# Zero matmuls ahead of each convolution stage's first unit, and re-cut edges of a quantising stage, on Trainium2

## The edit

Four things are done. (1) Before the first unit of each convolution stage TensorE multiplies zeros by zeros into the accumulators of that unit, 5 rounds of 8 matmuls in the first stage and 6 in the last; the first convolution then adds to them instead of starting afresh. (2) In the first chunk of the quantising stage the product of channel 1 with channel 0 is neither made nor summed, but copied from the product of channel 0 with channel 1. (3) The last chunk goes through rounding, miss, square and sum in quarters instead of halves, and its last stores are split between two queues. (4) The fit loads of the last stage's first four units are issued by ScalarE's queue instead of SyncE's, and the seam copies of the first unit follow its own input tile, ahead of the second unit's.

```diff
-def conv(pe, begun, weights, k, ps, first, second):
+def start_from_zero(pe, zeros, ps, rounds):
+
+    for n in range(rounds):
+        for a in range(2):
+            for c in range(4):
+                pe.matmul(ps[32 * c:32 * c + 32, a, :], zeros[64 * a:64 * a + 64, 0, 0:PAIR],
+                          zeros[64 * a:64 * a + 64, 0, :], start=n == 0, stop=False)
+
+
+def conv(pe, begun, weights, k, ps, first, second, begin=True):
...
-                                 start=kw == 0, stop=kw == 2)
+                                 start=begin and kw == 0, stop=kw == 2)
...
             pe.wait_ge(ready, N_READY)
+            start_from_zero(pe, zeros, ps[0], 5)
...
-                    conv(pe, begun, weights, 0, ps[0], x_seam[:, slot, :, :], x_rows[:, slot, :, :]) \
+                    conv(pe, begun, weights, 0, ps[0], x_seam[:, slot, :, :], x_rows[:, slot, :, :], at > 0) \
...
+    QUARTERS = tuple(slice(2 * CC * k, 2 * CC * (k + 1)) for k in range(BLK // 2))
...
+        def parts(n):
+
+            return QUARTERS if n == LAST else HALVES
...
 
-        def store(eng, n, ks):
+        def store(eng, n, ks, halves=range(2)):
 
             dst = rr[:, :, :].rearrange("i (p c r) w -> i p c r w", p=2, c=C)
-            for half in range(2):
+            for half in halves:
                 for k in ks:
                     eng.dma_start(block_rows(dst, k // 2, k % 2)[:, CC * n:CC * (n + 1), WH * half:WH * (half + 1)],
...
-                for half, part in enumerate(HALVES):
-                    if (n, half) == (LAST, 1):
+                for k, part in enumerate(parts(n)):
+                    if (n, k) == (LAST, 3):
                         break
-                    pool.wait_ge(fit_rounded, 2 * n + 1 + half)
+                    pool.wait_ge(fit_rounded, 2 * n + 1 + k)
...
-                        pool.wait_ge(loss_summed, 2 * n - 1 + half)
+                        pool.wait_ge(loss_summed, 2 * n - 1 + (k // 2 if n == LAST else k))
...
             chunks(step)
             sp.wait_ge(kept, LAST + 1)
             store(sp, LAST, (0, 1))
+            sp.wait_ge(kept, LAST + 2)
+            store(sp, LAST, (2, 3), (0,))
...
-            def square(n, half, part):
-                if (n, half) == (LAST, 1):
+            def square(n, k):
+                part = parts(n)[k]
+                if (n, k) == (LAST, 3):
                     act.wait_ge(last_miss_ready, 1)
                 else:
-                    act.wait_ge(miss_ready, 2 * n + 1 + half)
+                    act.wait_ge(miss_ready, 2 * n + 1 + k)
                 nc.scalar.activation(miss[:, part, :], miss[:, part, :], ACT.Square).then_inc(squared, 1)
 
-            def round_fit(n, r, half, part):
-                act.wait_ge(fit_ready, 2 * n + 1 + half)
+            def round_fit(n, r, k):
+                part = parts(n)[k]
+                act.wait_ge(fit_ready, 2 * n + 1 + k)
                 affine(fit[:, r, part, :], inv, magic).then_inc(fit_scaled, 1)
-                act.wait_ge(fit_scaled, 2 * n + 1 + half)
+                act.wait_ge(fit_scaled, 2 * n + 1 + k)
                 affine(fit[:, r, part, :], lsb, magic_lsb).then_inc(fit_rounded, 1)
...
-                round_fit(n, r, 0, HALVES[0])
...
-                round_fit(n, r, 1, HALVES[1])
-                square(n, 0, HALVES[0])
+                round_fit(n, r, 1)
+                square(n, 0)
                 if n + 2 < NCH:
                     quantise_raw(n + 2)
-                square(n, 1, HALVES[1])
+                square(n, 1)
+                if n == LAST:
+                    round_fit(n, r, 2)
+                    round_fit(n, r, 3)
+                    square(n, 2)
+                    square(n, 3)
...
             act.wait_ge(kept, LAST + 2)
-            store(act, LAST, (2, 3))
+            store(act, LAST, (2, 3), (1,))
...
-                for a in range(2):
-                    pe.wait_ge(prod_ready[a], n + 1)
-                    add_rows(sums[a], prod[a], range(BLK), ident[:, :]).then_inc(summed, 1)
-
-            def sum_loss(n, half):
-                pe.wait_ge(squared, 2 * n + 1 + half)
-                if half == 0 and n >= 1:
+                pe.wait_ge(prod_ready[0], n + 1)
+                add_rows(sums[0], prod[0], range(BLK), ident[:, :]).then_inc(summed, 1)
+                pe.wait_ge(prod_ready[1], n + 1)
+                if n >= 1:
+                    add_rows(sums[1], prod[1], range(BLK), ident[:, :]).then_inc(summed, 1)
+                else:
+                    for r in range(BLK):
+                        last = pe.matmul(sums[1][:, 1, :], ident[:, :], prod[1][:, CC * r + 1, :],
+                                         start=r == 0, stop=r == BLK - 1)
+                    last.then_inc(summed, 1)
+
+            def sum_loss(n, k):
+                pe.wait_ge(squared, 2 * n + 1 + k)
+                if k == 0 and n >= 1:
                     pe.wait_ge(kept, n)
-                add_rows(sums[3], miss, ROW_HALVES[half], ident[:, :]).then_inc(loss_summed, 1)
+                part = parts(n)[k]
+                add_rows(sums[3], miss, range(part.start // CC, part.stop // CC), ident[:, :]).then_inc(loss_summed, 1)
...
-            sum_loss(NCH - 1, 1)
+            for k in range(1, 4):
+                sum_loss(LAST, k)
...
             def first_products():
 
                 for a in range(2):
+                    own = rows(base[:, :, :])[:, :, a:, :]
                     given = rows(base[:, :, :])[:, :, a:a + 1, :]
-                    v.tensor_tensor(rows(prod[a][:, :, :]), rows(base[:, :, :]),
-                                    given.broadcast_to([128, BLK, CC, WH]), ALU.mult).then_inc(prod_ready[a], 1)
+                    v.tensor_tensor(rows(prod[a][:, :, :])[:, :, a:, :], own,
+                                    given.broadcast_to([128, BLK, CC - a, WH]), ALU.mult).then_inc(prod_ready[a], 1)
...
-                    v.tensor_reduce(mom[:, a, :, :].rearrange("p c b -> p (c b)"),
-                                    sums[a][:, :, :].rearrange("p c (b k) -> p (c b) k", k=BLK), AX.X, ALU.add) \
+                    c = 1 if (n, a) == (0, 1) else 0
+                    v.tensor_reduce(mom[:, a, c:, :].rearrange("p c b -> p (c b)"),
+                                    sums[a][:, c:, :].rearrange("p c (b k) -> p (c b) k", k=BLK), AX.X, ALU.add) \
                         .then_inc(mom_ready, 1)
                 dve.wait_ge(mom_ready, 3 * n + 3)
                 if n == 0:
+                    then(v.tensor_copy(mom[:, 1, 0, :], mom[:, 0, 1, :]))
...
-                dve.wait_ge(loss_summed, 2 * n + 2)
+                dve.wait_ge(loss_summed, 2 * n + len(parts(n)))
...
-                last.then_inc(fit_ready, 1)
+                    if n == LAST or k % 4 == 2:
+                        last.then_inc(fit_ready, 1)
...
-            dve.wait_ge(fit_rounded, 2 * NCH)
-            v.tensor_tensor(miss[:, HALVES[1], :], d[:, LAST % 3, HALVES[1], :].bitcast(F32),
-                            fit[:, LAST % 3, HALVES[1], :], ALU.subtract).then_inc(last_miss_ready, 1)
+            dve.wait_ge(fit_rounded, 2 * LAST + 4)
+            v.tensor_tensor(miss[:, QUARTERS[3], :], d[:, LAST % 3, QUARTERS[3], :].bitcast(F32),
+                            fit[:, LAST % 3, QUARTERS[3], :], ALU.subtract).then_inc(last_miss_ready, 1)
             select(LAST, LAST % 3)
...
                 sp.dma_start(left[:, slot, :, MIDDLE], x2[bass.ds(n - g, 1), :, :, :]).then_inc(tile_in[slot], 16)
                 for u in range(2):
-                    sp.dma_start(fit[64 * u:64 * u + 64, slot, 0, :], rr[bass.ds(n - UNITS * g, 1), :, :]) \
-                        .then_inc(tile_in[slot], 16)
+                    if at >= XR:
+                        sp.dma_start(fit[64 * u:64 * u + 64, slot, 0, :], rr[bass.ds(n - UNITS * g, 1), :, :]) \
+                            .then_inc(tile_in[slot], 16)
...
         def _(pe):
             pe.wait_ge(ready, N_READY)
+            start_from_zero(pe, zeros, ps[0][0], 6)
...
-                    conv(pe, begun, weights, K, ps[0][at % 2], x_seam[:, at % XR, :, :], x_rows[:, at % LR, :, :]) \
-                        .then_inc(conv_done[0], 1)
+                    conv(pe, begun, weights, K, ps[0][at % 2], x_seam[:, at % XR, :, :], x_rows[:, at % LR, :, :],
+                         at > 0).then_inc(conv_done[0], 1)
...
         def _(act):
+            for n in range(XR):
+                for u in range(2):
+                    act.dma_start(fit[64 * u:64 * u + 64, n, 0, :], rr[n:n + 1, :, :]).then_inc(tile_in[n], 16)
             act.wait_ge(ready, N_READY)
...
             for n in range(2):
                 layer_input(n, n, lambda d: 0)
-            for n in range(2):
                 even_seam(n, n)
```

More of the change, by code:

```diff
@@ L590, in step @@
             def step(n, r):
-                round_fit(n, r, 0, HALVES[0])
+                round_fit(n, r, 0)
                 if n + 2 < NCH:
                     scale_raw(n + 2)
```

(10 more changed lines are left out.)

## The program it belongs to

```python
def block(x, w1, b1, w2, b2):               # layers 0, 1 and 3
    return conv3x3(relu(conv3x3(x, w1, b1)), w2, b2) + x

def layer2(x):
    x_left = pad(x[..., :W - 1], left by 1)
    xc = x - x_left
    In_max = abs(xc).max()
    x1 = part_quant1(xc, In_max, 8)          # round(x / lsb) * lsb
    # for each 8x8 block of image 0: a1, a2 are channels 0 and 1
    a_base = [a1, a2, 1]
    flat = (max(a1) - min(a1) < 1e-6) & (max(a2) - min(a2) < 1e-6)
    ATA = a_base @ a_base.T                  # eye(3) where det == 0
    p = inv(ATA) @ a_base @ d                # least squares, each channel
    r1 = part_quant1(a_base.T @ p, In_max, 8)
    loss_sum = ((d1 - r1) ** 2).sum(-1)
    rr = where(loss_sum <= 10.0, r1, d1); rr = where(flat, d1, rr)
    return rr + x_left
```

## Where the time went without the edit

| what | value |
|---|---|
| time, median of 3 runs | 4384.72 us (4383.74 to 4385.03) |
| the profiled execution's own time | 4388.98 us |
| its span in the trace | 4387.3 us |
| TensorE (PE) busy | 4209.1 us, 96% |
| VectorE (DVE) busy | 3602.9 us, 82% |
| GpSimd (POOL) busy | 2534.4 us, 58% |
| ScalarE (ACT) busy | 2342.2 us, 53% |
| mean granted TensorE clock | 0.983 |

### One profiled run, no edit

The page is one execution under the profiler, slowest core; times in us unless marked ns, Lnnn a source line. Parts: engine busy times, 40 slices in busy tenths (PEclk is TensorE's granted clock), DMA queues, the critical chain, the costliest instruction groups (busy, mean ns, idle before and its releaser), DMA issues. The chain is left out here.

```text
span 4387.3 us, 183640 instructions
## 1 busy us (share of the span) xinstructions
PE 4209.1 (96%) x74466; PEld 1950.2 (44%) x74466; DVE 3602.9 (82%) x4260; ACT 2342.2 (53%) x2130; POOL 2534.4 (58%) x3375
## 2 busy tenths in 40 slices
PE   8999999999999999999999997774999999999998
PEld 3445556666654333334445543331533334443333
DVE  5777777777777777777777776996999999999998
ACT  4555555555555555555555543563666666666665
POOL 3444444444434444444444441882999998999998
PEclk9999999999999999999999998897999999999999
DMA  5555555555555655555555553445777777777776
GB/s 141 169 165 164 168 164 165 167 163 167 166 160 167 167 153 153 150 155 153 151 155 152 151 150 89 93 110 160 252 251 252 253 251 247 253 251 250 254 251 199
DMA packets 440104, 793.36 MB, mean 181 GB/s; under 512 B 103088, under 2 KB 135856, under 8 KB 439984
## 3 DMA queue, kind: packets, MB, share of 16 engines
q1 hardware_dynamic: 323504, 520.64, 38.8%
q0 software_dynamic: 114816, 269.16, 21.8%
q10 hardware_dynamic: 1664, 1.84, 0.1%
HBM read 352.92 MB, written 301.99 MB: 149 GB/s over the span
## 5 line engine op out<-in xcount | busy, mean ns | idle before, releaser
L85 PE MATMUL ps<-h_rows,weights 64*32 64x512 f32 x12288 | 1444.4, 591 | 9.4 <-DVE h_seam L369 8.9
L85 PE MATMUL ps<-h_seam,weights 64*32 64x512 f32 x12288 | 1447.1, 591 | 0.0
L886 POOL DMA_DIRECT2D out<-ow_b x2040 | 1217.1, 603 | 140.8 <-issue 73.7
L369 DVE COPY h_seam<-h_rows 32x1024 f32<-32x1024 f32 x1032 | 707.1, 685 | 605.9 <-ACT h_rows L333 589.8
L238 POOL TENSOR_TENSOR dw<-ow 128x1024 f32<-128x1024 f32 x256 | 483.9, 1890 | 1221.6 <-DVE ow L386 1221.6
L333 ACT ACTIVATE h_rows<-ps,bias_t 128x1024 f32<-128x1024 f32 x508 | 566.3, 1115 | 822.6 <-PE ps L85 799.4
L251 POOL DMA_DIRECT2D x_seam<-x_rows x1030 | 635.8, 623 | 351.5 <-DMA x_rows<-x_in 327.7
L85 PEld LDWEIGHTS ps<-h_rows,weights 64*32 64x32 f32 x12288 | 499.7, 106 | 593.4 <-issue 580.2
L85 PE MATMUL ps_b<-x_seam_b,weights 64*32 64x512 f32 x6192 | 726.6, 590 | 28.0 <-DVE x_seam_b L1027 28.0
L85 PE MATMUL ps<-x_seam,weights 64*32 64x512 f32 x6192 | 730.2, 592 | 21.2 <-DMA x_seam<-x_rows 13.8
L85 PE MATMUL ps<-x_rows,weights 64*32 64x512 f32 x6192 | 731.5, 592 | 0.0
(11 more groups left out here) (112 smaller groups left out, 5686.7 us busy)
## 6 DMA issues: line engine op xcount, KB each, us to landing
x_seam<-x_rows POOLq DMA_DIRECT2D x1030, 128.0 KB, 2.8
layer_rows<-ow SPq DMA_DIRECT2D x256, 512.0 KB, 3.2
left<-layer_rows SPq DMA_DIRECT2D x256, 512.0 KB, 4.1
out<-ow_b POOLq DMA_DIRECT2D x2040, 64.0 KB, 3.1
x_rows<-x_in SPq DMA_DIRECT2D x2036, 64.0 KB, 2.3
fit<-layer_rows SPq DMA_DIRECT2D x512, 128.0 KB, 3.9
layer_differences<-dw SPq DMA_DIRECT2D x128, 128.0 KB, 2.9
raw<-layer_differences SPq DMA_DIRECT2D x64, 256.0 KB, 5.5
```

The costliest lines, as they stand in the source:

```text
L85: last = pe.matmul(ps[32 * c:32 * c + 32, a, :], weights[64 * a:64 * a + 64, k, p, kw, :], src[64 * a:64 * a + 64, e, OFF - 1 + kw:OFF - 1 ...
L369: v.tensor_copy(seam[q:q + 32, slot, :, MIDDLE], rows[q:q + 32, r, :, MIDDLE]).then_inc(done, 1)
L886: eng.dma_start(pair_rows(out, g, u, v, m + p), ow[q:q + 32, slot, v, :]).then_inc(done, 16)
```

## On the chip

New time over old: 0.9951, so close to no change.

The changed kernel takes 4364.54 us (median of 5 runs, 4362.82 to 4367.06); in the same session the kernel before took 4383.74 us (5 runs, 4383.01 to 4385.03). The ratio is 0.9951 with a 95% interval of 0.994 to 0.9962, so 19.2 us by the medians. The profiled execution took 4364.54 us, its span is 4362.8 us, 24.5 us shorter than the span before.

What follows compares the result with a forecast made beforehand. TensorE was taken as nearly always busy inside the two convolution stages, so the gains lie at the stages' edges. Summed savings: 2.5 + 3.6 + 6.5 + 1.2 + 4 = 17.8 us, giving 4367 us, range 4360 to 4374.

Steps and rivals of the forecast that it cites:

- The slower pace of the loops: Last stage's loop: settles slower after its changed start; 0.07 us for each of 258 units gives all back, about 4385 us.
- Behind the last fit: Quantising stage, end: two of four quarters summed before the last fit is ready, the rest starting sooner; 6.5 us saved.
- First moments: Quantising stage, start: VectorE awaits two first sums of 14.64 us on TensorE; half the second goes, 3.6 us saved.
- Start of the first stage: First stage, start: zeros before the rows land let the first convolution run at full rate; about 2.5 us saved.
- Last stores on two queues: Quantising stage, end: splitting the last stores, 4.11 us on one queue, saves 1.2 us.
- Start of the last stage: Last stage, start: new order and zeros count 4.5 us, less 0.5 us for a later third tile; 4 us saved.
- 2.5 us for the zeros: Last stage, start: zeros halve the first convolution, 2.5 us more at most.
- letting the first convolution go after the first tile: Last stage, start: first convolution no longer awaits the second tile, but shared bandwidth lands tiles later; 2 us net.

## Afterwards

### Why the prediction was right, and where its terms were wrong

The kernel became 19.2 us faster (4364.5 against 4383.7 us, medians); forecast were 17.8 us, from 4384.7 to 4367 us (range 4360 to 4374). The main cause is less waiting at the edges of the three stages, and the largest part of it, 6.7 us, comes from summing the last chunk in quarters, half of them before the last fit is written. Cutting the two profiled spans at the same events gives, before less after, 3.9 us at the start of the first stage, 4.0 us to the first moments of the quantising stage, 6.7 us behind its last fit, minus 1.1 us in the hand-over to the last stage and 4.9 us at that stage's start: 18.4 us. The slower pace of the loops, which the forecast named as the strongest way to fail, did not come: the median distance between units is 10.31 us in the first stage and 5.19 us in the last, before and after.

- **Behind the last fit, forecast 6.5 us, measured 6.7: right, and the largest part.** The reasoning was that two of four quarters would be summed before the last fit. In the trace half of the sums run while VectorE still writes fits. With the last chunk in halves again the stretch went from 9.3 to 15.7 us.
- **First moments, forecast 3.6 us, measured 4.0: right.** Half of the first chunk's second product sum is left out, and TensorE's sums end last there; with the full product made again the stretch grew from about 18.4 to 21.8 us.
- **Start of the first stage, forecast 2.5 us, measured 3.9, of which about 2.1 are sure.** The step was that zeros before the rows land bring the first convolution to full rate, and it held: its activation starts at 16.5 to 16.9 us in every kernel with five rounds, against 18.9 before; with a single round it was 19.1 us. The rest is the second convolution. It follows 2.5 us of idle time, and took 2.9 us to its activation in two executions and 4.4 to 4.6 us in three others with the same instructions there; before it took 4.6 us.
- **Last stores on two queues, forecast a gain of 1.2 us, measured a loss of 1.1.** The failing step counted on two queues to issue sooner. From the last copy to the next stage's first load it was 7.9 us with the second half's four stores on one queue, both in the kernel before and in the changed kernel with its two splits undone, and 9.0 us with two stores on each queue, also where the next stage's loads were back on one queue. With the split, the two issues on SyncE's queue took 1.54 and 2.19 us, where its first took 0.59 us, and the last issue ended 4.7 us after the last copy instead of 4.1 to 4.2. The Trainium skill, "DMA: Bandwidth & Descriptors", section "Issuing engines are not separate DMA queues", says that issuing from several engines saves only the sequencer's time, since the transfers share the same engines. In this case's trace not even that time was saved. Why the issues took longer stays open.
- **Start of the last stage, forecast 4 us, measured 4.9: the size came out near by luck, the division was wrong.** The forecast counted 2.5 us for the zeros and 2 us for letting the first convolution go after the first tile, less 0.5 us. The zeros were worth nothing clear here: with one round of zeros, and the first convolution at half rate, the stretch still kept 4.2 of the 4.9 us, and the third unit began 6.8 us after the second tile's sum with the first convolution at either rate. With the zeros alone, on the old order, it kept 0.3 us. The new order carries it: with the loads on one queue and the zeros in both kernels, the order alone made 3.9 us. The first unit is worked while the second tile is still loading, and then the second tile's load, not the first convolution, is on the chain. What the fit loads' second queue adds on the new order is not shown (0.6 us one way, 0.7 us the other). With the split loads and zeros but the seam copies late, one execution was 2.7 us longer than the kernel before.

The error of the stores (2.3 us) and the undershoot at the other edges cancel in part, which the total alone would have hidden. The edges are also not the whole record. Where a loop ends, TensorE can stand still for 1.3 to 3.4 us, and the unit behind comes 2.3 to 4.8 us late. The profiled execution of the kernel before had two such stalls in the first stage (about 9 us together) and none in the last. The changed kernel and its four variants with five rounds of zeros had none in the first and one in the last; with one round it was one in each. Each stall begins within 1.2 us of a 16 KB transfer of instructions, the first for over 500 us. So the likely reason is code that was not there yet when the loop was left, and a change that makes the code longer moves such places; no run tested this. It is part of the time: with the last chunk in halves the kernel was 14.9 us faster than the kernel before in the same session, and with the old start of the last stage and the full product 16.9 us, where their edges sum to 10.6 and 7.9 us; with one round it was 14.3 us, where they sum to 13.0. In the session of the result only 0.8 us lie between the sum of the edges and the medians, but the kernel before took 4383.7 us there and 4386.7 and 4388.4 us in two others, so how much of the 19.2 us the stalls made stays open.

### What to carry to other kernels

Filling a wait with idle matmuls paid here only where they ran to within 0.8 us of the real ones, and only where the first real matmul was on the chain: look at what the next unit waits for once the first is faster. Letting the first unit go as soon as its own tile was there brought 3.9 us. Cutting work so that half of it ran before the last producer ended brought 6.4 us, more than any other part. Splitting a few last stores over two queues cost 1.1 us, so read in the trace when the next stage can start, not how many queues issue.

### What was not expected of the hardware

After the zeros TensorE kept its 2.4 GHz over 0.6 to 0.8 us of idle time in the first stage and 1.2 us in the last (0.59 us a matmul), and had fallen to 1.2 GHz after 3.83 and 6.19 us in the last (1.03 us). After 2.5 us it was one or the other: in the changed kernel the second convolution ran through at 0.59 us a matmul, while with both splits undone its first matmul already took 0.99 us after the same 2.5 us. At the end of a loop TensorE stood still for 1.3 to 3.4 us with no wait in the profile, in some kernels and not in others, next to a transfer of instructions; the unit behind came 2.3 to 4.8 us late.
